# Routing the tokens of a mixture of experts in two parts, with the end of attention between expert blocks

## What was changed

The routing is done twice. Part 0 routes the first six batches (12 tiles of 128 tokens) and takes, for each expert, only complete blocks of 128 rows, 17 blocks in all; a token that fills no complete block gets a place past the table (`FAR`). Part 1 routes all 16 tiles, leaves out what the first part took, and makes the other 22 blocks, so that there are 39 as before. Steps 8 and 9 are gone: the context, residual, norm and logits of the last two batches are written into the expert loop, and so is the second routing, in blocks 7 to 15 of every engine's stream (`LATE_TOP`, `LATE_TABLE`). The expert loops are unrolled, and registers with an expert's offsets are loaded four at a time. So that expert blocks and the end of attention can stand in PSUM together, the banks are laid out anew, and `yp` has one bank where it had two. The multiplication of the one-hot matrix by the token numbers moves from POOL to DVE. The bias load is cut in three, and each part is issued as soon as its place is free.

```diff
 BLOCKS = (TOPK * N + E * (P - 1)) // P
+EARLY_B = 6
+EARLY_T = EARLY_B * TT
+EARLY = (TOPK * EARLY_T * P - E * (P - 1) + P - 1) // P
+LATE = BLOCKS - EARLY
+FAR = 64.0 * P
...
         at[0] = 0
-        hot_lo = carve(region_x, TOPK * NT * P, F16).rearrange("p (s c) -> p s c", c=P)
-        hot_blk = carve(region_x, TOPK * NT * BLOCKS, F16).rearrange("p (s c) -> p s c", c=BLOCKS)
-
+        hot_lo = [carve(region_x, TOPK * EARLY_T * P, F16).rearrange("p (s c) -> p s c", c=P)]
+        xg = [carve(region_x, ROW, I32) for _ in range(4)]
+        hot_blk = [carve(region_x, TOPK * EARLY_T * EARLY, F16).rearrange("p (s c) -> p s c", c=EARLY)]
+        assert at[0] <= EARLY_T * D
+        at[0] = EARLY_T * D
+        hot_lo.append(carve(region_x, TOPK * (NT - EARLY_T) * P, F16).rearrange("p (s c) -> p s c", c=P))
+        hot_blk.append(carve(region_x, TOPK * NT * LATE, F16).rearrange("p (s c) -> p s c", c=LATE))
         at[0] = 0
-        xg = [carve(region_x, ROW, I32) for _ in range(4)]
-        xgT = [carve(region_x, 4 * P, F16) for _ in range(2)]
+        xgT = [carve(xn_flat, 4 * P, F16) for _ in range(2)]
         at[0] = 0
...
         rout16 = rout.bitcast(F16)
-        gvp = [ps[:, 0:2, :], ps[:, 2:4, :]]
-        hTp = ps[:, 4, :]
-        xTp = ps[:, 5, :].bitcast(F16)
-        yp = [ps[:, 6, :], ps[:, 7, :]]
+        gvp = [[ps[:, 3, :], ps[:, 4, :]], [ps[:, 5, :], turn]]
+        hTp = pa
+        xTp = uden_bank.bitcast(F16)
+        yp = pb[:, 0:D]
+        table_bank = [turn, rout]
...
+                if final(b):
+                    return
...
             steps(sp, step)
 
+            def biases(first, last):
+
+                cols = slice(first * EB, last * EB)
+                sp.dma_start(region_a[:, cols], bffn.rearrange("a d -> (a d)")[cols].partition_broadcast(P),
+                             ).then_inc(bias_in, 16)
+
+            def gates(part):
+
+                first, last = PARTS[part]
+                sp.wait_ge(comb_done, 3 * (part + 1))
+                sp.dma_start(rows_v[:, first:last, D:],
+                             comb[:, first * E:last * E].bitcast(I32).rearrange("p (j c) -> p j c", c=E),
+                             ).then_inc(gates_stored[part], 16)
+
+            sp.wait_ge(t_mm, (B - 1) * HG)
+            sp.wait_ge(q_mm, B)
+            sp.wait_ge(lt_mm, B)
+            sp.wait_ge(yT_done, B)
+            biases(0, 3)
+            sp.wait_ge(t_mm, B * HG)
+            sp.wait_ge(pv_mm, (B - 1) * HG)
+            biases(3, 5)
             sp.wait_ge(pv_mm, B * HG)
-            sp.wait_ge(exp_done, B * HG)
-            sp.dma_start(region_a[:, :], bffn.rearrange("a d -> (a d)").partition_broadcast(P),
-                         ).then_inc(bias_in, 16)
-
-            sp.wait_ge(comb_done, 3)
-            sp.dma_start(rows_v[:, :, D:], comb[:, :].bitcast(I32).rearrange("p (j c) -> p j c", j=NT),
-                         ).then_inc(gates_stored, 16)
+            biases(5, E)
+            gates(0)
+            sp.wait_ge(base_stored, 16 * EARLY_B)
+            results(B - 2)
+            row_store(B - 2)
+            results(B - 1)
+            row_store(B - 1)
+            gates(1)
             sp.wait_ge(base_stored, 16 * B)
...
+                        gate_exp(0)
...
+            def gate_exp(part):
+
+                tiles = slice(*PARTS[part])
+                act.wait_ge(route_v[part], R_DIFF)
+                act.activation(ex[:, tiles], diff[:, tiles], ACT.Exp).then_inc(route_a, 1)
...
+            ctx_high(B - 1, 0)
             turn_out(0, 0)
             turn_out(1, 1)
+            ctx_high(B - 1, 1)
             silu(0)
+            x2_high(B - 2)
             h_high(0, 0)
             turn_out(2, 0)
             silu(1)
 
-            def blk(i, q4, last):
-                h_high(i - 1, 1 - q4 % 2)
-                if not last:
-                    turn_out(i + 1, 1 - q4 % 2)
+            for i in range(2, BLOCKS):
+                h_high(i - 1, (i - 1) % 2)
+                if i == 4:
+                    x2_high(B - 1)
+                if i + 1 < BLOCKS:
+                    turn_out(i + 1, (i + 1) % 2)
                 silu(i)
-                gate(i - 2, q4 % 2, (q4 + 2) % 4)
-
-            for i in range(2, 6):
-                blk(i, i % 4, False)
-            with act.Fori(0, (BLOCKS - 7) // 4) as j:
-                for u in range(4):
-                    blk(j * 4 + (u + 6), (u + 2) % 4, False)
-            blk(BLOCKS - 1, (BLOCKS - 1) % 4, True)
+                if i == 3:
+                    x2_turn_out(B - 2)
+                if i == 6:
+                    x2_turn_out(B - 1)
+                if i == LATE_TOP + 1:
+                    gate_exp(1)
+                gate(i - 2, i % 2, (i - 2) % 4)
...
+            combine(0)
+            w_low(B - 1, 2)
+            pool.wait_ge(rows_stored, 16 * EARLY_B)
+            pool.wait_ge(gates_stored[0], 16)
+            pool.wait_ge(base_stored, 16 * EARLY_B)
             pool.wait_ge(idx_done, 4)
             for i in range(4):
                 gather(i, i)
-
-            for i in range(BLOCKS):
-                if i + 4 < BLOCKS:
-                    gather(i + 4, i % 4)
+            rstd(B - 2, var2, ve2, rs2, rstd2)
+            x2_low(B - 2)
+            gather(4, 0)
+            gather(5, 1)
+            rstd(B - 1, var2, ve2, rs2, rstd2)
+            x2_low(B - 1)
+
+            for i in range(EARLY - 6):
                 add_rows(i, i % 2)
+                gather(i + 6, (i + 6) % 4)
+            combine(1)
+            add_rows(EARLY - 6, (EARLY - 6) % 2)
+            add_rows(EARLY - 5, (EARLY - 5) % 2)
+            pool.wait_ge(rows_stored, 16 * B)
+            pool.wait_ge(gates_stored[1], 16)
+            pool.wait_ge(base_stored, 16 * B)
+            pool.wait_ge(idx_done, 8)
+            gather(EARLY, EARLY % 4)
+            gather(EARLY + 1, (EARLY + 1) % 4)
+            for i in range(EARLY - 4, BLOCKS):
+                add_rows(i, i % 2)
+                if i + 6 < BLOCKS:
+                    gather(i + 6, (i + 6) % 4)
...
+            def tile_ranks(part):
+
+                first, last = PARTS[part]
+                n = (last - first) * E
+                left = both[:, first * E:last * E].rearrange("p (j e) -> p e j", e=E)
+                bank = table_bank[part]
+                pe.wait_ge(route_v[part], R_TOP2)
+                if part == 0:
+                    pe.wait_ge(mrow_done, B * HG)
+                else:
+                    pe.wait_ge(logit_done, B)
+                pe.matmul(bank[:, 0:n], tri16[:, :], left, start=True, stop=True)
+                pe.matmul(bank[:, n:2 * n], one16[:, :], left, start=True, stop=True).then_inc(route_mm, 1)
...
+            def token_table(part):
+
+                out_cols = table_bank[part][:, 2 * P:2 * P + (EARLY, LATE)[part]]
+                tiles = (EARLY_T, NT)[part]
+                for k in range(TOPK):
+                    for j in range(tiles):
+                        if part == 0:
+                            left = hot_lo[0][:, k * EARLY_T + j, :]
+                            if (k * EARLY_T + j) % CHUNK == 0:
+                                pe.wait_ge(hot_done, (k * EARLY_T + j) // CHUNK + 1)
+                        elif j < EARLY_T:
+                            left = hot_lo[0][:, k * EARLY_T + j, :]
+                        else:
+                            left = hot_lo[1][:, k * (NT - EARLY_T) + j - EARLY_T, :]
+                        if part == 1 and k == 0 and j == 0:
+                            pe.wait_ge(hot_done, TOPK * EARLY_T // CHUNK + TOPK)
+                        mm = pe.matmul(out_cols, left, hot_blk[part][:, k * tiles + j, :], start=(k == 0 and j == 0),
+                                       stop=(k == TOPK - 1 and j == tiles - 1))
+                mm.then_inc(table_mm, 1)
...
-                split_mm(yp[q][:, 0:D], lambda a, k: hT[q][a][:, k * P:(k + 1) * P],
+                if begun(i):
+                    pe.wait_ge(y_done, i + CREDIT)
+                else:
+                    pe.wait_ge(x1_done, B)
+                split_mm(yp, lambda a, k: hT[q][a][:, k * P:(k + 1) * P],
...
+            mix(B - 1, 0, (B - 1) % 2)
+            mix(B - 1, 1, (B - 1) % 2)
+            tile_ranks(0)
+            token_table(0)
             pe.wait_ge(wlo_done, WC * B)
             pe.wait_ge(idx_done, 4)
-            at = expert_values(mybir.EngineType.PE, wat, 0, 2, EW)
+            loaded = load_offsets(0)
             turn_in(0, 0, 1)
             turn_in(1, 1, 1)
             gv_mul(0, 0, at[0])
+            o_mul(B - 1)
             gv_mul(1, 1, at[1])
             turn_h(0)
             turn_in(2, 2, 1)
-
-            def blk(i, q, u4, n4, last, here, before):
-
-                gv_mul(i, q, here)
+            for i in range(2, BLOCKS):
+                gv_mul(i, i % 2, at[i])
+                if i + 1 == loaded:
+                    if loaded == EARLY:
+                        pe.wait_ge(idx_done, 8)
```

(197 more changed lines are left out.)

347 lines of the change are left out of this document (198 added, 149 removed).

## What the kernel has to compute

```python
x = x + jnp.tanh(g_xattn[0]) * xattn(_layernorm(x), ctx_1024, Wq, bq, Wk, bk, Wv, bv, Wo, bo)   # causal, 8 heads
x = x + jnp.tanh(g_ffn[0]) * moe(_layernorm(x), Wg, W1, b1, W2, b2, W3, b3)

def moe(xt, ...):                          # 2048 tokens, E = 8 experts, hidden 512
    gout = xt @ Wg.T
    topv, topi = jax.lax.top_k(gout, 2)
    w = softmax(topv)
    comb = einsum('tke,tk->te', one_hot(topi, E), w)
    g = einsum('th,efh->etf', xt, W1) + b1[:, None, :]
    v = einsum('th,efh->etf', xt, W2) + b2[:, None, :]
    eo = einsum('etf,ehf->eth', silu(g) * v, W3) + b3[:, None, :]
    return einsum('eth,te->th', eo, comb)
```

## The kernel as it stood

| | before |
|---|---|
| measured time, median of 3 | 425.04 us |
| profiled execution: its own time | 424.86 us |
| profiled execution: span, first to last instruction | 422.7 us |
| PE busy (share of the span) | 313.6 us (74%) |
| DVE busy | 274.0 us (65%) |
| ACT busy | 204.0 us (48%) |
| POOL busy | 216.7 us (51%) |
| mean granted TensorE clock | 0.919 |

### Profiler output for the unedited kernel

One profiled execution on the slowest core, in us unless ns is written; L12 is line 12 of the kernel. 1 busy time (PEld: TensorE's weight loads), 2 busy tenths in 40 slices (PEclk: granted clock), 3 DMA queues, 4 the chain that ended last, 5 costly groups with the idle time before them and its releaser, 6 DMA issues. The chain is left out here.

```text
span 422.7 us, 8957 instructions
## 1 busy us (share of the span) xinstructions
PE 313.6 (74%) x2844; PEld 216.7 (51%) x2867; DVE 274.0 (65%) x557; ACT 204.0 (48%) x334; POOL 216.7 (51%) x163
## 2 busy tenths in 40 slices
PE   0686888769778875320489899988989898989940
PEld 0464667657666653210256566655556565656530
DVE  4553989899898887589066556656565555656440
ACT  4266588969777766110234344534343434444330
POOL 6045747849675763316314455646464545464421
PEclk9958999999999999555599999999999999999995
DMA  7947366664745750194103323233232323232210
GB/s 238 256 170 175 99 179 172 208 176 149 194 151 159 152 189 26 50 397 130 53 13 44 59 41 50 42 50 53 45 51 44 62 39 60 50 50 41 39 15 0
DMA packets 28933, 44.10 MB, mean 104 GB/s; under 512 B 6544, under 2 KB 23056, under 8 KB 28784
## 3 DMA queue, kind: packets, MB, share of 16 engines
q1 hardware_dynamic: 21424, 34.36, 27.0%
q0 software_dynamic: 7488, 9.48, 13.9%
HBM read 29.04 MB, written 9.37 MB: 91 GB/s over the span
## 5 line engine op out<-in xcount | busy, mean ns | idle before, releaser
L675 POOL DMA_INDIRECT out<-y_out,scatter_rows x39 | 61.8, 1584 | 91.3 <-ACT y_out L543 54.7
L700 PE MATMUL ps<-ffn_w_hi,region_x 128*128 x312 | 100.0, 383 | 10.9 <-issue 9.7
L700 PE MATMUL ps<-ffn_w_lo,region_x 128*128 x156 | 59.6, 382 | 0.0
L1273 DVE COPY slot_gate<-region_x 128x1 f32 x39 | 6.0, 154 | 82.3 <-PE ps L700 82.3
L700 PE MATMUL ps<-ffn_w_hi,region_w 128*128 x312 | 57.5, 273 | 0.2 <-DVE region_w L1290 0.2
L591 POOL TENSOR_TENSOR ffn_w_lo<-region_w,ffn_w_hi 128x1024 f16<-128x1024 f32 (+1 forms) x24 | 51.8, 2162 | 8.6 <-ACT region_w L394 8.6
L700 PEld LDWEIGHTS ps<-ffn_w_hi,region_x 128*128 128x128 f16 x312 | 30.7, 98 | 46.4 <-issue 14.6
L531 ACT ACTIVATE region_w<-ps 128x512 f16<-128x512 f32 x39 | 23.3, 596 | 64.6 <-PE ps L914 64.6
L666 POOL DMA_INDIRECT region_x<-token_rows,gather_rows x39 | 41.4, 1063 | 19.9 <-issue 11.0
L1277 DVE SCALAR_TENSOR_TENSOR region_w<-ps,region_a 128x512 f32<-128x512 f32 x78 | 50.3, 686 | 0.5
L543 ACT ACTIVATE y_out<-region_w,slot_gate 128x256 f32<-128x256 f32 x39 | 19.8, 508 | 47.2 <-DVE region_w L1295 37.3
(11 more groups left out here) (154 smaller groups left out, 676.4 us busy)
## 6 DMA issues: line engine op xcount, KB each, us to landing
region_w<-in_wffn SPq DMA_DIRECT2D x24, 512.0 KB, 4.4
region_a<-in_bffn SPq DMA_DIRECT2D x1, 5120.0 KB, 14.4
region_a<-in_y SPq DMA_DIRECT2D x8, 256.0 KB, 4.1
region_a<-q_hi SPq DMA_DIRECT2D x16, 128.0 KB, 3.0
region_a<-k_hi SPq DMA_DIRECT2D x16, 128.0 KB, 3.6
out<-region_x SPq DMA_DIRECT2D x8, 256.0 KB, 5.1
token_rows<-x2h SPq DMA_DIRECT2D x8, 256.0 KB, 2.2
region_x<-in_x SPq DMA_DIRECT2D x1, 1792.0 KB, 12.2
```

What stands on the lines that cost most here:

```text
L675: pool.indirect_dma_start(out_flat, bass.IndirectOffsetOnAxis(ap=idx_s[:, i:i + 1], axis=0), yo[q][:, :], None, bounds_check=N - 1, oob_is ...
L700: mm = pe.matmul(dst, left(a, k), right(c, k), start=(n == 0), stop=(n == 3 * kts - 1))
```

## A guess before measuring

It took a serial DVE chain to bound the kernel from batch 5's logits to the first expert eviction, then PE. Its sum was 425.0 - 21.5 + 10.5 = 414 us; it predicted 413 us, range 405 to 422.

## Timing with the edit

New time over old: 0.964, so faster.

The changed kernel takes 410.84 us (median of 4, 407.34 to 411.02) beside 425.48 us for the kernel before in the same comparison; the ratio is 0.964, 95% interval 0.9593 to 0.9687, so 3.6% faster. Its profiled execution spans 409.1 us, before 422.7.

The account below looks back on a forecast made before the run.

Parts of the forecast that it names:

- Step 1: Logits of batch 5 to first expert product: routing starts earlier, first product at 186.5 us instead of 208.07, 21.5 us saved.
- Step 2: Expert blocks after the early start: added PE work, blocks waiting for DVE, late gather and second routing give back 10.5 us.
- the gather at the seam: Gather 17, where the two routing parts meet: needs the second table two blocks ahead, costing about 2 us.
- Step 3: DVE during expert blocks: second routing adds some 18 us, mostly hidden in idle time of about 17 us, 1 us lost.
- Step 4: Expert blocks, read from 240 to 280 us: PE bounds them, busy 37.5 of 40 us, at 4.9 us a block.
- The rival of the prediction: Blocks 2 to 16: DVE's late chain adds 1.5 us each, seam gathers stall 5 more: 428 us; slower had 0.09.

## Looking back

### Why the prediction was right, and where its steps were wrong

The forecast was 413 us (405 to 422; its sum gave 414) and faster with a chance of 0.87; the kernel takes 410.84 us, 3.6% less than 425.48. The time was right, in good part by luck: two errors of 10 and 12.5 us cancelled.

**The main cause of the measured outcome is the expert loops, not the earlier start.** Two side effects of the rewrite carry the time: the loops over expert blocks are unrolled, and each gather of 128 rows is issued one output add earlier. The kernel before with just these two, and its routing in one part, took 410.96 us, a ratio of 0.9605 (0.9507 to 0.9703) beside the 0.964 of the whole change. It has none of the rest of the change (the PSUM layout, the bias load in three, the multiplication on DVE), so none of that is needed for the gain. Routing in two parts starts the expert blocks 21.5 us earlier, but the first seventeen blocks then take 97.8 us, where the one-part kernel with the same two side effects takes 75.5; that is 22.3 us, and the gain is gone.

**Step 1, the size of the early start: right.** It said that routing would begin behind the logits of batch 5, that the chain on DVE would be 21 us and the gather rows ready at 181 us instead of 202, and that the first product would come at 186.5 us instead of 208.07. They came at 179.1 and 185.45 us, and the first eviction at 190.77 instead of 212.26. The chain itself took 19.5 us (159.59 to 179.12); the parts that it named add up to 20.3 (19.3 + 4 + 1 - 4), not 21.

**Step 2, what would be given back: mis-sized.** It allowed 10.5 us: 2.5 for the output product of batch 7, 3 for turns, logits and tables on PE, 2 for DVE, 2 for the gather at the seam, 1 for the second routing. From block 0 to 17 the changed kernel lost 17.0 us against the kernel before, and 3.5 more behind the last block. Beside the one-part kernel with the same loops and gather order it lost 22.3 us over these seventeen blocks, and four intervals between first evictions, each with a wait of PE of 1.9 to 2.7 us in it, carry 18.1 of them: 4.5, 4.5, 4.9 and, at the seam, 4.2 (9.06, 9.41, 9.13 and 8.75 us instead of 4.56, 4.91, 4.21 and 4.56). All the others together cost 4.2 us. So the terms for added work were large enough; what it missed were waits made by program order. PE stood 2.4 us twice, for the turned tokens that ACT copies only behind the silu of a block; with the gate logits one block later on PE these two intervals were 4.56 us each and the kernel took 401.2 us. POOL stood 11.4 us at the low part of batch 7 with a ready output add and a gather behind it in its stream, so PE waited 2.7 us for gather 6; with that one call moved behind them this wait was gone and the kernel took 402.3 us. Of the 9.3 us by which its span was shorter, 4.4 stand in the interval of that wait; 3.3 of the rest are a higher clock behind the two waits for turned tokens, which are as long as before, and 1.5 stand ahead of the first eviction, before the moved call. The seam had 2 us in the sum and cost 4.2. In the changed kernel each of the four stalls also brought clock: over the 4 us behind them the granted clock was 0.57, 0.59, 0.64 and 0.57, so that PE ran most of that time at 1.2 GHz. Behind the stall at 206.9 us this made the block 1.6 us longer than the same block at 2.4 GHz behind an equal stall.

**Step 3, the second routing under the expert blocks: right in kind.** It said that DVE idles 15.7 of 40 us and most of the second routing hides. DVE was busy 9.90 of 10 us at its fullest (266 to 276 us), and from block 8 to 17 the changed kernel lost only 1.2 us, seam included. But the one-part kernel with the same loops and gather order takes 41.0 us for these nine intervals, so the second routing, the seam and the last logits together cost 4.7 of the changed kernel's 45.7 us.

**Step 4, what a block costs: the step that failed.** It read a block as 4.9 us bound by PE, from 49 DVE instructions in 40 us, and took that pace as it is for the kernel after. The 4.9 us were a mean of three blocks of 4.5 to 4.7 and one of 6.0 to 7.1 at the edge of each loop; the 2.5 us in 40 in which PE was idle were those edges and late gathers (from 230 to 395 us PE stood 8.8 us at eight edges and 3.7 us for gathers). After the change 21 intervals in a row are 4.56 us, and the last 21 intervals took 95.8 us instead of 108.3: 12.5 us that the prediction has nowhere. The unrolling stood in the diff, and the sum has no term for it. Unrolling alone took 417.0 us, with PE then waiting 12 times and 7.7 us in all for gathers; with the gathers issued one add earlier as well, 411.0. With the routing in two parts but the last 17 blocks in loops and their gathers as before, the kernel took 418.0 us, in its own comparison 0.9742 of the time before (0.9658 to 0.9827). Its span was 5.9 us shorter, and 5.3 us is what unrolling and gather order gave the first seventeen blocks of the one-part kernel. Beside the one-part kernel's 411.0 the whole change has 410.8, so the two parts of the routing net about nothing, to within some 5 us: an early gain of 21.5 and a loss as large. Where one of the waits of step 2 is taken away, they do pay: 402.3 or 401.2 us.

**Why the sum came out.** An underestimate of the loss by 10 us (20.5 instead of 10.5) was cancelled by a gain of 12.5 us that was not in the sum. That is luck, not method.

**The rival of the prediction** (428 us, DVE's late chain pushing every block from 2 to 16 by 1.5 us, the single bank of `y` making PE wait) did not come: no wait of PE for `y` was over a microsecond, and blocks 8 to 17 were late by 1.2 us where 1.5 us each would be 13.5. Nor do its parts give its time: fifteen blocks at 1.5 us and 5 at the seam are 27.5 us, and 428 is 14 above the sum of 414.

**The end.** The last blocks give 3.5 us back, and not by the routing in two parts: from block 38 to the end the one-part kernel with the same loops and gather order takes 25.4 us, the changed kernel 24.8, the kernel before 21.3. POOL's output adds form a chain, each waiting until the one before has landed. After the change:

```profile
382.81 1.57 POOL L727 DMA_INDIRECT out<-y_out,scatter_rows  x1 [3.15 <-DMA out<-y_out,scatter_rows]
...
387.47 1.55 POOL L727 DMA_INDIRECT out<-y_out,scatter_rows  x1 [3.10 <-DMA out<-y_out,scatter_rows]
...
391.31 0.51 ACT L592 ACTIVATE y_out<-region_w,slot_gate 128x256 f32<-128x256 f32 x1 [3.01 <-DMA out<-y_out,scatter_rows]
```

From add to add it is 4.66 us (387.47 - 382.81), of which 1.57 is the instruction. That agrees with the Trainium skill, Perfetto Trace Analysis, DMA Instruction — SWDGE (GPSIMD): the profiler ends such an instruction when its descriptors are written, not when the data has moved. A block is 4.56 us now, so the adds fall behind, and the end waits for them. This was read from the trace; no run tried it.

### What to carry to other kernels

Price every line of a diff, not only its idea: an unrolled loop or a gather moved by one place can be worth more than the reordering it came with. Before taking a mean per block as the bound of an engine, list the single intervals; a pattern of three short and one long is a loop edge, not a rate. When work is woven into another stage, write down for each in-order engine what stands ahead of the instruction that feeds the critical one, and when its input is made.

### What the runs showed of the hardware

- The block at a loop edge (loops on PE, DVE and ACT, register loads on PE and DVE) took 6.0 to 7.1 us instead of 4.56. Not all of that was to be had: with the loops unrolled and the loads moved the kernel fell by 9.0 us over nine edges, and PE waited for gathers instead. With the loop gone and the loads left, PE's idle time at the edges fell from 9.7 to 4.6 us, about 0.57 us each, and the kernel from 426.04 to 420.74 us (ratio 0.9786 to 0.9983). The Trainium skill, Advanced Engine Details and Errata, Control Flow Timing, has about 108 ns for a compare-and-branch. PE's edge lost several times that with its loop, which held the block numbers in registers besides the branch, and for the cost of a loop the measurement decides.
- The same wait of 2.38 us before the same matmul cost half clock behind it in one kernel (0.57 over 4 us) and none in another (1.00), with 1.6 us of difference in the block. A short stall on PE has a price that its own length does not show. What decided between the two is open.
- No cost of the longer unrolled code shows, with 21 intervals in a row at 4.56 us: the instruction queue on the profile's page moved 23 packets instead of 12, 0.4% of its span instead of 0.2%.
